# First stage of a Macaron layer: two more tiles loaded ahead of W1, and PSUM banks taken one by one

### What is the reference?

```python
def _ffn(x):                       # both halves of the Macaron layer
    gf = _global_net(x.mean(axis=1, keepdims=True))      # 3 small layers on the mean token
    out = x
    for _ in range(3):
        tf = _coupling_net(out)    # gelu(h @ w1 + b1), gelu(@ w2 + b2), gelu(@ w3 + b3), sigmoid(@ w4 + b4)
        coupling = 0.1 + adaptive_range * (0.7 * gf + 0.3 * tf - 0.5) * 2.0
        o_r, o_i, p_r, p_i = jnp.split(out, 4, axis=-1)
        out = out + coupling * jnp.concatenate([p_r, -p_i, -o_r, o_i], axis=-1)
    return out

x = x + 0.5 * _ffn(_layernorm(x))
x = x + _attn(_layernorm(x))       # causal linear attention with elu + 1, and a memory term
x = x + 0.5 * _ffn(_layernorm(x))
```

### What was edited?

- The loads of tiles 4 and 5 are issued without waiting for W1's first half (the wait now stands in front of tile 6), and their statistics are taken with those of the first block.
- The sums of W1's first half are formed after the first block's transposed copy and feature sums; sums and differences of the second half in step 4 in place of step 6.
- The statistics of tiles 6 to 10 come a step earlier, the normalization of tiles 4 and 5 in step 4, that of 6 and 7 in step 8.
- Layer 2 waits for each of its four banks in front of its first matmul, not for all at the start; this holds in every block and cycle of phases A and C (except the last block's, which has its own code).
- Blocks 1 to 3 are transposed feature tile by feature tile, so that a bank is full after eight transposes, and the banks are taken one by one; block 0 keeps its order by tokens.

```diff
--- before.py
+++ after.py
@@ -64,10 +64,10 @@
 P_TURNED = 4
 P_ROOMS = 3
 P_STEPS = range(4, 27)
-P_STATS = {4: (4,), 5: (5,), 6: (6,), 7: (7,), 8: (8,), 9: (9,), 10: (10, 11), 11: (12,),
+P_STATS = {5: (6,), 6: (7,), 7: (8,), 8: (9,), 9: (10,), 10: (11,), 11: (12,),
            12: (13, 14), 13: (15,), 14: (16,), 15: (17,), 16: (18, 19, 20), 17: (21,), 18: (22,),
            19: (23,), 20: (24,), 21: (25, 26), 22: (27,), 23: (28, 29, 30, 31)}
-P_NORM = {7: (4, 5), 9: (6, 7), 11: (8, 9), 12: (10, 11), 14: (12,), 15: (13, 14), 16: (15,),
+P_NORM = {4: (4, 5), 8: (6, 7), 11: (8, 9), 12: (10, 11), 14: (12,), 15: (13, 14), 16: (15,),
           17: (16, 17), 18: (18, 19), 19: (20,), 20: (21,), 21: (22,), 22: (23, 24),
           23: (25,), 24: (28, 29), 25: (30, 31)}
 P_NORM_BEHIND = {23: (26, 27)}
@@ -471,17 +471,22 @@
 
         def transposes(ph, b):
 
-            bks = [take(("T", ph, b, bk2)) for bk2 in range(4)]
-            for tt in range(NTT):
-                te.wait_ge(*xn_ok.at((ph, b, tt)))
-                for dt in range(DT):
-                    dst = ps[:, bks[dt // 2], :].bitcast(BF16)
-                    at = dt % 2 * T + tt * 128
-                    i = te.transpose(out=dst[:, at:at + 128],
-                                     in_=xtok_tile(ph, b, tt)[:, dt * 128:(dt + 1) * 128],
-                                     identity=idb[:, :])
-                    if tt == NTT - 1 and dt % 2 == 1:
-                        i.then_inc(bank_full[bks[dt // 2]], 1)
+            steps = [(dt, tt) for dt in range(DT) for tt in range(NTT)]
+            if b == 0:
+                steps = [(dt, tt) for tt in range(NTT) for dt in range(DT)]
+            bks = {}
+            for dt, tt in steps:
+                if dt == 0:
+                    te.wait_ge(*xn_ok.at((ph, b, tt)))
+                if dt % 2 == 0 and tt == 0:
+                    bks[dt // 2] = take(("T", ph, b, dt // 2))
+                dst = ps[:, bks[dt // 2], :].bitcast(BF16)
+                at = dt % 2 * T + tt * 128
+                i = te.transpose(out=dst[:, at:at + 128],
+                                 in_=xtok_tile(ph, b, tt)[:, dt * 128:(dt + 1) * 128],
+                                 identity=idb[:, :])
+                if tt == NTT - 1 and dt % 2 == 1:
+                    i.then_inc(bank_full[bks[dt // 2]], 1)
 
         def xt_ready(ph, b):
             if ph == "A" and b < P_TURNED:
@@ -516,7 +521,7 @@
             i.then_inc(bank_full[bk], 1)
 
         def layer2(ph, b, k):
-            bks = [take(("L2", ph, b, k, et)) for et in range(4)]
+            bks = []
             if ph == "A" and b == 0 and k == 0:
                 te.wait_ge(*w2_ld.at("w2"))
             steps = [(kt, et) for kt in range(L2_ALL) for et in range(4)]
@@ -524,6 +529,8 @@
             for kt, et in steps:
                 if kt % 2 == 0 and et == 0:
                     te.wait_ge(*h1_ok.at((ph, b, k, kt // 2)))
+                if kt == 0:
+                    bks.append(take(("L2", ph, b, k, et)))
                 i = te.matmul(out=ps[:, bks[et], :], lhsT=w2[:, kt, et * 128:(et + 1) * 128],
                               rhs=ffn[ph]["h1"][:, kt, :], start=(kt == 0), stop=(kt == DT - 1))
                 if kt == DT - 1:
@@ -1731,11 +1738,11 @@
         v.tensor_tensor(out=gact, in0=gsig, in1=actv, op=ALU.mult).then_inc(*misc_ok.up("misc"))
         v.wait_ge(*misc_ok.at("misc"))
 
-        for tt in range(NTT):
-            statistics("P", 0, tt)
-        prepare_sums(0)
+        for j in range(NTT + 2):
+            statistics("P", j // 4, j % 4)
         transposed(0)
         feature_sums("A", 0)
+        prepare_sums(0)
         prepare_differences(0)
         token_sums("P", 0)
         for i in P_STEPS:
@@ -1744,7 +1751,7 @@
             if i in P_UV:
                 uv_group("A", P_UV[i][0], 3 * P_UV[i][1] + 1)
                 uv_group("A", P_UV[i][0], 3 * P_UV[i][1] + 2)
-            if i == 6:
+            if i == 4:
                 prepare_sums(1)
                 prepare_differences(1)
             if i in P_T:
@@ -2127,7 +2134,7 @@
         for i in range(SEQ // 128):
             if i >= 8:
                 q.wait_ge(*xn_ok.at(("P", (i - 8) // 4, i % 4)))
-            if i == 4:
+            if i == 6:
                 q.wait_ge(*w1_ld[0].at("w1"))
             q.dma_start(out=x0_ring[:, i % 8, :],
                         in_=hs[i * 128:(i + 1) * 128, :]).then_inc(*x0_ld[i % 8].up(i, 16))
```

### What did one profiled run look like?

How to read it: one execution, slowest core, us unless ns; L and a number is a source line. 1 busy time by engine, 2 the same in 40 slices (tenths; PEclk the granted TensorE clock), 3 DMA queues, 4 the chain that set the end, 5 groups by cost and what they waited for, 6 DMA issues and landing times.

```text
span 1646.4 us, 28410 instructions; the slowest of 8 cores (1638.3 to 1646.4 us)
## 1 busy us (share of the span) xinstructions
PE 1563.5 (95%) x8284; PEld 732.3 (44%) x8284; DVE 1066.2 (65%) x1988; ACT 945.8 (57%) x1451; POOL 340.9 (21%) x886
## 2 busy tenths in 40 slices
PE   4898999999999799999999999999999999999994
PEld 2453444444434344444444444444444444444453
DVE  5977676466565775747475665757365567776777
ACT  3685778785787623352534152433515677777776
POOL 3450243321323320201111020201020010111125
PEclk9999999999999899999999999999999999999998
DMA  8775157264197762242424243332332114444215
GB/s 198 197 234 129 46 146 181 75 150 109 45 205 177 252 179 69 86 103 84 122 75 131 39 141 52 128 66 89 87 122 56 26 52 129 110 121 116 90 52 205
DMA packets 162021, 192.44 MB, mean 117 GB/s; under 512 B 116944, under 2 KB 124112, under 8 KB 160592
## 3 DMA queue, kind: packets, MB, share of 16 engines
q1 hardware_dynamic: 140768, 111.18, 25.9%
q0 software_dynamic: 21104, 79.44, 16.5%
HBM read 100.16 MB, written 78.64 MB: 109 GB/s over the span
## 4 chain that ended last, share of the span: by engine, by line
PE 75%; DVE 9%; ACT 5%; issue 5%; DMA 3%; POOL 1%; DVEq 0%; ACTq 0%; POOLq 0%; SPq 0%
PE ps L527 15%; PE ps L609 13%; PE ps L515 11%; PE ps L673 7%; PE ps L688 6%; PE ps L598 6%; PE ps L706 5%; PE ps L537 4%; PE ps L584 3%; PE ps L692 2%; PE ps L638 2%; DMA x_ring<-hs 1%; DMA x_d<-xr 1%; PE ps L546 1%; DVE bnq L1236 1%
## 5 line engine op out<-in xcount | busy, mean ns | idle before, releaser
L527 PE MATMUL ps<-h_a,w 128*128 128x512 bf16 x768 | 174.3, 383 | 12.8 <-ACT h_a L952 9.7
L900 ACT ACTIVATE xtok<-xr,st_nmr,st_r 128x1024 bf16<-128x1024 f32 x32 | 39.7, 1241 | 231.2 <-POOL st_nmr L1852 230.6
L527 PE MATMUL ps<-h_c,w 128*128 128x512 bf16 x672 | 150.5, 379 | 5.1 <-ACT h_c L952 5.0
L1117 ACT ACTIVATE ebuf<-ps 128x512 bf16<-128x512 f32 x128 | 75.7, 595 | 134.5 <-PE ps L609 130.8
L515 PE MATMUL ps<-xt,w 128*128 128x512 bf16 x512 | 132.0, 380 | 4.7 <-DVE w L1300 3.7
L1800 POOL TENSOR_SCALAR tmp<-mv 128x1 f32<-128x1 f32 (+2 forms) x59 | 13.5, 229 | 568.1 <-DVE mv L1239 564.3
L1126 ACT ACTIVATE s_bf<-s_f 128x512 bf16<-128x512 f32 x208 | 120.8, 619 | 11.9 <-PE ps L692 11.9
L527 PEld LDWEIGHTS ps<-h_a,w 128*128 128x128 bf16 x768 | 74.3, 98 | 110.1 <-issue 25.5
L673 PE MATMUL ps<-wmo,sq 128*128 128x512 bf16 x512 | 120.7, 384 | 0.0
L1593 DVE TENSOR_TENSOR s_f<-s_f,ps 128x512 f32<-128x512 f32 x192 | 119.5, 678 | 0.3
L609 PE MATMUL ps<-xt,wq_sb 128*128 128x512 bf16 x512 | 117.7, 379 | 0.0
(11 more groups left out here) (261 smaller groups left out, 2965.4 us busy)
## 6 DMA issues: line engine op xcount, KB each, us to landing
x_d<-xr POOLq DMA_DIRECT2D x64, 512.0 KB, 3.6
xr<-x_d SPq DMA_DIRECT2D x60, 512.0 KB, 3.6
x_ring<-hs SPq DMA_DIRECT2D x32, 512.0 KB, 10.8
xr<-hs SPq DMA_DIRECT2D x32, 512.0 KB, 5.3
xn_d<-xtok POOLq DMA_DIRECT2D x64, 256.0 KB, 4.3
out<-xr POOLq DMA_DIRECT2D x24, 512.0 KB, 3.5
sk_d<-sk SPq DMA_DIRECT2D x7, 1024.0 KB, 4.5
out<-xr SPq DMA_DIRECT2D x8, 512.0 KB, 2.8
```

Of the source, the lines that this page charges most:

```text
L527: i = te.matmul(out=ps[:, bks[et], :], lhsT=w2[:, kt, et * 128:(et + 1) * 128], rhs=ffn[ph]["h1"][:, kt, :], start=(kt == 0), stop=(kt == ...
L1117: s.activation(out=ebuf[:, n % 2, :], in_=ps[:, bk, :], func=AF.Exp).then_inc(*e_ok.up(n))
```

### How long did it take before?

| what | value |
|---|---|
| three timed runs | 1647.21, 1730.5 and 1796.23 us |
| the profiled execution | 1648.02 us, span of its slowest core 1646.4 us |
| PE, DVE, ACT, POOL busy in the span | 95%, 65%, 57%, 21% |
| chain that ended last: PE, DVE, ACT, issue, DMA | 75%, 9%, 5%, 5%, 3% |
| layer 2 (L527), phase A, 768 matmuls | 174.3 us busy, 12.8 us idle before them |

### What was expected?

The prediction took VectorE to bound the first 120 us, where the change acts; 4 us kept there plus 1 us from the banks made 5 us off 1648.0 us, so 1643 us, likely between 1635 and 1652 us.

### What happened to the run time?

Change in run time: -0.26%.

The changed kernel takes 1643.99 us (median of 18 runs) and the kernel before 1648.55 us (18 runs). The ratio is 0.9974, 95% interval 0.9966 to 0.9982, so about 4.3 us are gained, 0.26%. The medians are over all runs, while runs in which the cores of one die showed a lower clock are left out of every ratio here.

A forecast was written before the change was run, and what follows sets the result against it.

The forecast's parts named there:

- 4 us from the order of VectorE's work: First 120 us: of 5.6 us taken off VectorE's full stretch and TensorE's wait, some is given back and 4 us kept.
- 1 us from the banks: Layer 2: banks taken one by one remove at most two waits for evictions, 1.4 and 1.3 us; 1 us counted.
- VectorE limits the first stage: First 120 us: VectorE, busy 28.59 of 30.30 us from 41.70 us, is the limit; work removed earlier counts almost whole.
- the 9.53 us of the load: Kernel start: VectorE has nothing to do while W1's first half loads, 9.53 us; two tiles' statistics move into it.
- The 5.6 us counted as two savings of 2.8 us: First stage: two tiles' statistics move into idle time, 2.8 us; four operations on W1's second half move ahead, 2.8 us.
- a fear that the DMA would bring it later: Kernel start: W1's first half shares the DMA with 1 MB more, giving back some of the 5.6 us.
- W1's second half may not have landed when VectorE asks for it: First stage: the second half, now asked for sooner, may not have landed, giving back some of the 5.6 us.

### Why the prediction held in its total and missed in its terms

The forecast was 1643 us, 5 us less than before: 4 us from the order of VectorE's work and 1 us from the banks. Measured were 1643.99 us and about 4.3 us.

**The main cause.** The gain comes from two parts of the change that work only together. Tiles 4 and 5 are loaded without waiting for W1 (layer 1's weights, loaded in two halves; VectorE forms sums and differences of each), and their statistics fill VectorE's idle time. And the sums of W1's first half stand behind the first block's transposed copy and feature sums, which TensorE needs for its first layer-1 matmul. With the first half's sums alone put back ahead of the copy, the changed kernel took 1647.75 us, a ratio of 0.9999 (0.9990 to 1.0009) to the kernel before: the whole gain was gone. With the statistics left where they were and W1's preparation alone moved, the kernel took 1647.84 us, ratio 1.0004 (0.9994 to 1.0015). With both parts and the old bank order the ratio was 0.9984 (0.9974 to 0.9994), against 0.9974 (0.9966 to 0.9982) for the whole change.

**VectorE limits the first stage, and work taken off it before the full stretch that begins at 41.70 us reaches the end almost whole.** This held only under a condition that the forecast did not name. The statistics of two tiles, 2.8 us, did move into the early idle time when W1 was prepared at its old places, and nothing was gained (1647.45 us, 1.0002). With two more tiles sharing the DMA, W1's first half landed only at 21.2 to 22.1 us in that run, VectorE waited for it in front of the copy that TensorE needs, and layer 1 began at 26.3 us, 2.3 us later than before. In the new order VectorE does the copy and the feature sums while W1 is still on its way, finds it loaded on all eight cores, and layer 1 begins at 23.1 us. The idle time was also shorter than the 9.53 us of the load that the forecast gave it: before the change VectorE took statistics of the first block during the load, and waited 6.3 us.

**The 5.6 us counted as two savings of 2.8 us, one for the statistics and one for the second half of W1.** This is the step that failed. With the preparation of the second half put back in step 6 the kernel took 1644.21 us (1648.41 us for the kernel before, beside it), and its stage ended at 120.3 us against 119.9 us. By the traces its place is worth some tenths of a microsecond; the times, with an interval of 0.9968 to 1.0013, cannot resolve so little. TensorE's wait of 3.7 us for it before was not due to that place alone: with the second half in step 6 it was 0.8 and 0.4 us in the two runs in which the statistics of tiles 4 and 5 no longer stood in front, and 4.0 us in the run with only the banks changed, in which they did. The move whose place counts, the first half's, had no term in the sum, apart from a fear that the DMA would bring it later. That the remaining 4 us came out near the measured 4.3 us is in part luck.

**1 us from the banks.** Alone, the banks did not give it: with only the new bank order the ratio was 1.0005 (0.9995 to 1.0015), so at most 0.8 us is in it. The two waits did fall, from 1.3 and 1.4 us to 0.5 and 0.2 us, but the time from layer 2's first matmul to layer 3's first rose from 9.5 us to as much as 10.1 us. Beside the rest the term is open: the changed kernel with and without the new bank order had 0.9974 and 0.9984, 1.6 us apart, with intervals that overlap.

**W1's second half may not have landed when VectorE asks for it.** This happened: 1.3 us of waiting in the changed kernel, up to 4.2 us on one core when the bank order was put back. In the changed kernel it was small beside what the rest gave. The Trainium skill, "DMA: Bandwidth & Descriptors", section "Queues, rings and completion order", says that each DMA engine goes round between the queues that hold work for it, packet by packet. The traces agree in that W1's first half, from one queue, came later with two more tiles in another (by 17.7 to 20.5 us before, by 21.2 to 22.1 us with the two tiles and W1's preparation at its old places), but the turns between the queues were not looked at.

**Between the middle and the end of the stage some of the lead is lost.** In the changed kernel layer 3 of the first block begins 4.1 us sooner on the mean of the cores (76.0 against 80.1 us), and the stage ends 2.8 us sooner. The same happens with the banks changed alone (1.0 us sooner at layer 3, 0.2 us at the end), and it does not happen in the changed kernel with the old bank order (3.3 and 3.4 us). In these traces the loss goes with the new bank order: what this gains inside the stage is gone by its end, and the reason is open. VectorE's waits for ring tiles between 66 and 122 us, on the slowest cores, were 0.9 us before, 2.8 us in the changed kernel and 0.5 us with the old bank order in it; no run made these loads faster, so that they are the reason is not shown. All this rests on one execution of each kernel.

**Left open.** The first half's new place was not tried in the kernel before without the second half's, so whether it gives anything by itself without the two tiles is not known. The loads of tiles 4 and 5, their statistics and normalization, and the earlier steps of tiles 6 to 10 were always moved together, so their shares are not known either.

### What carries over to other kernels?

When work is moved into an engine's idle time, look at what stands behind the wait that made this time idle: if the wait stays in front of work that another engine needs, a heavier load in front of it can take back all that the move gave. Ask of each load not only when it lands but what is listed behind the first instruction that waits for it, and put there first what can do without it. Parts of a change that look like separate savings may have value only together, so their terms should not be added before it is seen which wait each removes.

### What did the runs show of the hardware that was not expected?

In the kernel before, W1's first half landed late on one core of each neighbouring pair: 17.7 and 20.4 us on cores 0 and 1, 20.3 and 18.6 us on 2 and 3, 18.3 and 20.5 us on 4 and 5, 20.5 and 17.8 us on 6 and 7. The pairs kept this difference: block 1's transposes began at 45.1 and 50.3 us on cores 0 and 1, and the four late cores had the four longest spans. In the kernel with only the bank order changed, whose loads at the start are the same, the late cores were 0, 3, 5 and 6 (19.8 to 20.6 us, against 16.8 to 17.9 us on the others), again one of each pair and again the four longest spans. So which core of a pair is late is not fixed.

The Trainium skill, "HBM Reference", section "Specifications (TRN2)", says that two cores share a memory domain and its bandwidth. The pairing in the traces agrees with it, but no run here had one core of a pair at rest, so that the shared memory is the reason was not shown.
